# Toeplitz mixer with three inverse blocks and one gating product per half, and a multiply-and-add normalization on GpSimd

**Trace summary.** How to read it: one execution, slowest core, us unless ns; L and a number is a source line. 1 busy time by engine, 2 the same in 40 slices (tenths; PEclk the granted TensorE clock), 3 DMA queues, 4 the chain that set the end, 5 groups by cost and what they waited for, 6 DMA issues and landing times. The chain is left out here.

```text
span 2917.7 us, 56231 instructions
## 1 busy us (share of the span) xinstructions
PE 2573.9 (88%) x17848; PEld 2090.2 (72%) x17849; DVE 1356.6 (46%) x3639; ACT 958.5 (33%) x2979; POOL 678.1 (23%) x570
## 2 busy tenths in 40 slices
PE   5799999879999489998799889699995999999597
PEld 3566667769999466665688648599994777777496
DVE  5544444331111366662566730411113888887411
ACT  2211111114444233331222324144442655664032
POOL 2000000433333132220300160333331111112432
PEclk9999999869999799995899869699997999999598
DMA  5000000335222200000100030433222000001552
GB/s 139 5 0 0 0 0 3 105 129 133 34 37 36 62 1 2 2 2 1 44 0 0 4 94 0 134 95 95 36 34 62 1 0 0 0 0 37 166 153 60
DMA packets 86035, 124.49 MB, mean 43 GB/s; under 512 B 15388, under 2 KB 70691, under 8 KB 85881
## 3 DMA queue, kind: packets, MB, share of 16 engines
q1 hardware_dynamic: 62649, 93.63, 10.5%
q0 software_dynamic: 22640, 29.17, 6.2%
q10 hardware_dynamic: 640, 0.30, 0.1%
HBM read 94.26 MB, written 33.60 MB: 44 GB/s over the span
## 5 line engine op out<-in xcount | busy, mean ns | idle before, releaser
L2352 ACT ACTIVATE ffn_hid<-ffn_ph,ffn_b 128x128 f32<-128x128 f32 x872 | 320.2, 367 | 494.9 <-PE ffn_ph L2332 435.6
L2332 PEld LDWEIGHTS ffn_ph<-ffn_xbT,moe_w 128*128 128x128 f32 x3488 | 412.8, 195 | 10.9 <-issue 5.5
L2332 PE MATMUL ffn_ph<-ffn_xbT,moe_w 128*128 128x128 f32 x3488 | 413.8, 278 | 4.3 <-DVE ffn_xbT L2365 2.7
L2339 PE MATMUL ffn_py<-moe_w,ffn_hid 128*128 128x256 f32 x1744 | 394.5, 379 | 0.0
L2339 PEld LDWEIGHTS ffn_py<-moe_w,ffn_hid 128*128 128x128 f32 x1744 | 323.2, 190 | 39.0
L2301 POOL DMA_INDIRECT hd_dram<-ffn_yb,ffn_put x109 | 173.3, 1590 | 337.3 <-DVE ffn_yb L2377 337.3
L1697 ACT ACTIVATE attn_pr<-attn_sc,attn_nb 82x165 f32<-82x165 f32 (+1 forms) x512 | 198.7, 389 | 23.0 <-PE attn_pt L1611 16.7
L2373 DVE TENSOR_TENSOR ffn_ya<-ffn_py,moe_b 128x256 f32<-128x256 f32 x109 | 46.3, 425 | 328.5 <-PE ffn_py L2339 328.5
L2365 DVE COPY ffn_xbT<-ffn_pt 128x256 f32<-128x256 f32 x112 | 47.6, 425 | 323.6 <-PE ffn_pt L2323 321.3
L2292 POOL DMA_INDIRECT ffn_xb<-xnd_dram,ffn_take x115 | 120.2, 1046 | 233.1 <-DVE ffn_take L2366 194.3
L1673 POOL TENSOR_TENSOR attn_km<-attn_kT,attn3r_hm 128x1320 f32<-128x1320 f32 x32 | 75.9, 2391 | 348.5 <-DVE attn_kT L1747 348.5
(11 more groups left out here) (309 smaller groups left out, 4425.8 us busy)
## 6 DMA issues: line engine op xcount, KB each, us to landing
moe_w<-in_W_dram SPq DMA_DIRECT2D x48, 1024.0 KB, 7.8
hd_dram<-h SPq DMA_DIRECT2D x6, 720.0 KB, 4.8
xnd_dram<-layer_xn SPq DMA_DIRECT2D x6, 720.0 KB, 6.0
hd_dram<-h SPq DMA_DIRECT2D x6, 600.0 KB, 4.1
xnd_dram<-layer_xn SPq DMA_DIRECT2D x6, 600.0 KB, 4.1
moe_b<-in_b_dram SPq DMA_DIRECT2D x24, 128.0 KB, 8.4
h<-hd_dram SPq DMA_DIRECT2D x4, 720.0 KB, 7.1
out_dram<-hd_dram SPq DMA_DIRECT2D x1, 2640.0 KB, 10.4
```

What stands on the lines that cost most here:

```text
L2332: last = nc.tensor.matmul(ph[m % 4][:, 0:SB], w1[s][:, k, m * P:(m + 1) * P], xbT[:, k, :], start=(k == 0), stop=(k == KD - 1))
L2339: last = nc.tensor.matmul(py[:, 0:D], hid[:, m, :], w2[s][:, m, :], start=(m == 0), stop=(m == KF - 1))
L2352: nc.scalar.activation(hid[:, m, :], ph[m % 4][:, 0:SB], func, bias=b1[:, ds((WS * i + s) * KF + m, 1)]).then_inc(h_ready, 1)
```

**Old kernel.**

- time, median of 3 runs: 2912.66 us (2912.4 to 2915.9)
- profiled execution, its own time: 2919.47 us
- its span: 2917.7 us
- mean granted TensorE clock: 0.919
- PE busy: 2573.9 us (88%)
- DVE busy: 1356.6 us (46%)
- ACT busy: 958.5 us (33%)
- POOL busy: 678.1 us (23%)

**Task.**

```python
def _layernorm(x, axis=-1, eps=1e-05):
    m = jnp.mean(x, axis=axis, keepdims=True)
    v = jnp.var(x, axis=axis, keepdims=True)
    return (x - m) / jnp.sqrt(v + eps)

def _L0_attn_ref(x, u_w, u_b, v_w, v_b, o_w, o_b, pos_w, pos_b, lw0, lb0, ...):
    u = jax.nn.silu(x @ u_w + u_b)                       # (16, 165, 768)
    v = jax.nn.silu(x @ v_w + v_b)
    v = v.reshape(b, n, H, DH).transpose(0, 2, 1, 3)
    ...
    a = jnp.concatenate([zero, pos, zero], axis=1)       # coefficients of a causal Toeplitz matrix
    m = 2 * n
    av = jnp.fft.rfft(a, m, axis=1)
    xv = jnp.fft.rfft(v, m, axis=2)
    tv = jnp.fft.irfft(av[None] * xv, m, axis=2)[:, :, :n, :]
    out = tv.transpose(0, 2, 1, 3).reshape(b, n, H * DH)
    out = u * out
    return out @ o_w + o_b
...
h = h + _L0_attn_ref(_layernorm(h, axis=-1), ...)
h = h + _L0_ffn_ref(_layernorm(h, axis=-1), ...)
```

**Modification.** The third block of frequencies gets its two parts 64 partitions apart (rows 0 to 54 and 64 to 118 of 119, zeros between), so that the complex product of those 55 frequencies is formed on VectorE as a straight product, two crossed products that read one part and write the place of the other, and a sum. There are then three `y` blocks and three inverse matmuls per tile instead of four. The three tiles of a half share one PSUM bank and are gated in one product of 3 x 165 columns. In `project_norm` GpSimd computes x * rstd + shift instead of (x - mean) * rstd, and VectorE makes shift = -mean * rstd for a group in one more operation.

```diff
@@ -39,6 +39,8 @@
 CT = C1 // P
 NF = 330
 FA = 110
+FB = N - FA
+FH = 64 + FB
 E = 8
 FF = 1024
 KF = FF // P
@@ -171,7 +173,7 @@
         lb = r.sb("lb", [QP, 3, R])
         ow = r.sb("ow", [R, C1])
         ob = r.sb("ob", [QP, C1])
-        fm = r.sb("fm", [QP, 2, 4 * FA])
+        fm = r.sb("fm", [QP, 2, 2 * FA + 2 * FH])
         hh = r.sb("hh", [Q0, 2, R])
         sq = r.sb("sq", [Q0, 2, R])
         ss = r.sb("ss", [Q0, 2])
@@ -292,7 +294,8 @@
                 for c in range(2):
                     for j in range(4):
                         act.wait_ge(sp_done, 4 * c + j + 1)
-                        nc.scalar.activation(spec[:, j, c * HC:(c + 1) * HC], pt[j][0:FA, 0:HC], ACT.Copy).then_inc(sp_free, 1)
+                        rows = FA if j < 2 else FH
+                        nc.scalar.activation(spec[0:rows, j, c * HC:(c + 1) * HC], pt[j][0:rows, 0:HC], ACT.Copy).then_inc(sp_free, 1)
                     deviation(2 + c)
 
             @block.vector
@@ -472,8 +475,10 @@
                     for j in range(4):
                         if c:
                             pe.wait_ge(sp_free, j + 1)
+                        rows = FA if j < 2 else FH
+                        first = j * FA if j < 2 else 2 * FA + (j - 2) * FH
                         for q, (_, m) in enumerate(QT):
-                            last = nc.tensor.matmul(pt[j][0:FA, 0:HC], fm[0:m, q, j * FA:(j + 1) * FA],
+                            last = nc.tensor.matmul(pt[j][0:rows, 0:HC], fm[0:m, q, first:first + rows],
                                                     co[0:m, q, c * HC:(c + 1) * HC], start=(q == 0), stop=(q == 1))
                         last.then_inc(sp_done, 1)
 
@@ -633,11 +638,12 @@
     with Room(core, name) as r:
         mv = r.sb("mv", [TT, NT, 2])
         rstd = r.sb("rstd", [TT, NT])
+        shift = r.sb("shift", [TT, NT])
         ring = None if keep is not None else r.sb("ring", [TT, S, D])
         py = [r.ps(f"py{s}") for s in range(S)]
         tp = [r.ps(f"tp{s}") for s in range(3)]
-        y_done, added, biased, stats, aggr, var, sd, rs, xn_ready, tp_ready, xT_ready = core.sems(
-            "y_done", "added", "biased", "stats", "aggr", "var", "sd", "rs", "xn_ready", "tp_ready", "xT_ready")
+        y_done, added, biased, stats, aggr, var, sd, inverted, rs, xn_ready, tp_ready, xT_ready = core.sems(
+            "y_done", "added", "biased", "stats", "aggr", "var", "sd", "inverted", "rs", "xn_ready", "tp_ready", "xT_ready")
 
         def xn(t):
             return keep[:, t, :] if keep is not None else ring[:, t % S, :]
@@ -709,7 +715,7 @@
                         pool.wait_ge(rs, g + 1)
                     if keep is None and t >= S:
                         pool.wait_ge(tp_ready, t - S + 1)
-                    nc.gpsimd.tensor_scalar(xn(t), h[:, t, :], mv[:, t, 0:1], rstd[:, t:t + 1], ALU.subtract, ALU.mult).then_inc(xn_ready, 1)
+                    nc.gpsimd.tensor_scalar(xn(t), h[:, t, :], rstd[:, t:t + 1], shift[:, t:t + 1], ALU.mult, ALU.add).then_inc(xn_ready, 1)
 
                 if skip is not None:
                     skip.add(pool, 2)
@@ -762,7 +768,10 @@
                 def invert(g):
                     first, end = GROUPS[g]
                     dve.wait_ge(sd, g + 1)
-                    nc.vector.reciprocal(rstd[:, first:end], rstd[:, first:end]).then_inc(rs, 1)
+                    nc.vector.reciprocal(rstd[:, first:end], rstd[:, first:end]).then_inc(inverted, 1)
+                    dve.wait_ge(inverted, g + 1)
+                    nc.vector.scalar_tensor_tensor(shift[:, first:end], mv[:, first:end, 0], -1.0, rstd[:, first:end],
+                                                   ALU.mult, ALU.mult).then_inc(rs, 1)
 
                 for t in range(NT + 3):
                     if t < NT:
@@ -784,8 +793,8 @@
         self.ub = self.buffer("ub", [P, CT], a["u_b"])
         self.vw = self.buffer("vw", [P, KD, C1], columns(a["v_w"]))
         self.vb = self.buffer("vb", [QP, C1], spread(a["v_b"], QP))
-        self.fm = self.buffer("fm", [QP, 2, 3 * FA], a["dft"])
-        self.gm = self.buffer("gm", [FA, 4, N], a["idft"])
+        self.fm = self.buffer("fm", [QP, 2, 2 * FA + FH], a["dft"])
+        self.gm = self.buffer("gm", [FH, 3, N], a["idft"])
 
 
 def toeplitz_mixer(core, spec, uT, inputs):
@@ -801,10 +810,13 @@
         m2 = r.sb("m2", [FA, HC])
         m3 = r.sb("m3", [FA, HC])
         m4 = r.sb("m4", [FA, HC])
-        y = r.sb("y", [FA, 4, C1])
+        straight = r.sb("straight", [FH, HC])
+        crossed = r.sb("crossed", [FH, HC])
+        y = r.sb("y", [FH, 3, C1])
         pv = [r.ps(f"pv{j}") for j in range(2)]
         pf = [r.ps(f"pf{j}") for j in range(4)]
         pi = [r.ps(f"pi{j}") for j in range(2)]
+        cleared, = core.sems("cleared")
         (xs_ready, v_done, v_biased, v_ready, f_done, f_read, y_ready, u_done, u_ready, i_done, i_free) = core.sems(
             "xs_ready", "v_done", "v_biased", "v_ready", "f_done", "f_read", "y_ready",
             "u_done", "u_ready", "i_done", "i_free")
@@ -845,20 +857,23 @@
 
                                 pe.wait_ge(f_read, 4 * b + 2 * c + 1)
                             for j in ((0, 1), (2,))[pair]:
+                                rows = FA if j < 2 else FH
                                 for q, (_, m) in enumerate(QT):
-                                    last = nc.tensor.matmul(pf[j + c * pair][0:FA, 0:HC], fm[0:m, q, j * FA:(j + 1) * FA],
+                                    last = nc.tensor.matmul(pf[j + c * pair][0:rows, 0:HC], fm[0:m, q, j * FA:j * FA + rows],
                                                             v[0:m, q, c * HC:(c + 1) * HC], start=(q == 0), stop=(q == 1))
                             last.then_inc(f_done, 1)
 
                 def inverse(b, half):
 
                     for c in range(half * CT // 2, (half + 1) * CT // 2):
-                        pe.wait_ge(f_read, 4 * b + 2 * (c // 3) + 4)
-                        pe.wait_ge(i_free, CT * b + c + 1)
-                        for j in range(4):
-                            last = nc.tensor.matmul(pi[c % 2][:, 0:N], y[:, j, c * P:(c + 1) * P], gm[:, j, :],
-                                                    start=(j == 0), stop=(j == 3))
-                        last.then_inc(i_done, 1)
+                        pe.wait_ge(y_ready, 2 * b + c // 3 + 1)
+                        if c % 3 == 0:
+                            pe.wait_ge(i_free, 2 * b + half + 1)
+                        for j in range(3):
+                            rows = FA if j < 2 else FH
+                            last = nc.tensor.matmul(pi[half][:, c % 3 * N:(c % 3 + 1) * N], y[0:rows, j, c * P:(c + 1) * P], gm[0:rows, j, :],
+                                                    start=(j == 0), stop=(j == 2))
+                    last.then_inc(i_done, 1)
 
                 pe.wait_ge(inputs.ready, inputs.total)
                 make_v(0, 0)
@@ -886,7 +901,7 @@
                                                  ACT.Silu).then_inc(v_ready, 1)
                     for c in range(CT):
                         act.wait_ge(u_done, CT * b + c + 1)
-                        act.wait_ge(i_free, CT * b + 2)
+                        act.wait_ge(i_free, 2 * b + 2)
                         nc.scalar.activation(us[:, c, :], pv[c % 2][:, 0:N], ACT.Silu,
                                              bias=ub[:, c:c + 1]).then_inc(u_ready, 1)
 
@@ -914,26 +929,32 @@
                         cs = slice(c * HC, (c + 1) * HC)
 
                         dve.wait_ge(f_done, 4 * b + 2 * c + 1)
-                        nc.vector.tensor_tensor(m1[:, :], pf[0][0:FA, 0:HC], spec[:, 0, cs], ALU.mult)
-                        nc.vector.tensor_tensor(m2[:, :], pf[1][0:FA, 0:HC], spec[:, 1, cs], ALU.mult)
-                        nc.vector.tensor_tensor(m3[:, :], pf[1][0:FA, 0:HC], spec[:, 0, cs], ALU.mult)
-                        nc.vector.tensor_tensor(m4[:, :], pf[0][0:FA, 0:HC], spec[:, 1, cs], ALU.mult).then_inc(f_read, 1)
+                        nc.vector.tensor_tensor(m1[:, :], pf[0][0:FA, 0:HC], spec[0:FA, 0, cs], ALU.mult)
+                        nc.vector.tensor_tensor(m2[:, :], pf[1][0:FA, 0:HC], spec[0:FA, 1, cs], ALU.mult)
+                        nc.vector.tensor_tensor(m3[:, :], pf[1][0:FA, 0:HC], spec[0:FA, 0, cs], ALU.mult)
+                        nc.vector.tensor_tensor(m4[:, :], pf[0][0:FA, 0:HC], spec[0:FA, 1, cs], ALU.mult).then_inc(f_read, 1)
                         dve.wait_ge(f_read, 4 * b + 2 * c + 3)
-                        nc.vector.tensor_tensor(y[:, 0, cs], m1[:, :], m2[:, :], ALU.subtract)
-                        nc.vector.tensor_tensor(y[:, 1, cs], m3[:, :], m4[:, :], ALU.add).then_inc(y_ready, 1)
+                        nc.vector.tensor_tensor(y[0:FA, 0, cs], m1[:, :], m2[:, :], ALU.subtract)
+                        nc.vector.tensor_tensor(y[0:FA, 1, cs], m3[:, :], m4[:, :], ALU.add)
 
 
                         dve.wait_ge(f_done, 4 * b + 2 * c + 2)
```

(35 more changed lines are left out.)

**Outcome.** The edit saved 0.86% of the run time.

The kernel with the change takes 2888.56 us (median of 6 runs, 2875.33 to 2894.38); the kernel before takes 2911.55 us in the same comparison (6 runs, 2899.67 to 2915.9). The ratio of the runs is 0.9914, with a 95% interval of 0.9887 to 0.994, so the change saves about 25 us (the two medians alone differ by 23 us). The forecast was 2872 us, with a range of 2860 to 2886 us: 41 us less than before. The direction was right and the size was not.

A forecast was written before the change was run, and what follows sets the result against it. The prediction took TensorE to set the mixer's pace, and TensorE to wait behind POOL's normalization at the fused stages' ends. It summed 2912.7 - 24 (mixer) - 17 (fused stages) = 2871.7 us, say 2872, range 2860 to 2886.

The forecast's parts named there:

- The mixer's term: Mixer stage: 23 us over fifteen batches and about 1 us for the last, 24 us saved.
- Step "1.55 us per batch": Mixer batches: 1.77 us of TensorE time freed, about 0.2 us returned for gating; 23 us over fifteen batches.
- Step "the last batch gives about 1 us": Mixer's last batch: saves only about 1 us, as TensorE waits for the later spectrum.
- Step "17 us in the fused stages": Fused stages: faster POOL tiles save 2, 5, 5 and 6 us, less 1 us for VectorE's added operation.
- The rival: Mixer's cross-partition products cost 1.6 us, not 0.5; VectorE delays TensorE over 2 us per batch, about 2935 us; slower: 0.04.

The follow-up runs named there:

- run 15: Not a run's label: the text gives the standard deviation of one run's low-clock time as 15 to 16 us.

**Why the prediction was wrong.**

The forecast was 24 us from the mixer and 17 us from the fused stages, 41 us in all, 2872 us. Measured were about 25 us (ratio 0.9914). The mixer's term was too large: its stage gave 15 us. The term of the fused stages was right in size within their own windows. About 8 us more are missing between what the stages show and what the runs show. The runs point to the granted clock of TensorE, which the sum took as constant everywhere but at the stage ends, but they do not prove it.

**The main cause of the gain.** TensorE loses a quarter of the mixer's inverse transform: its busy time in the mixer fell from 382.9 to 362.0 us, and a batch from 24.53 to 23.39 us (for the busy time two traces with equal attention stages were compared). GpSimd's normalization fell from 1218 to 557 ns per tile (the forecast took 500), and the four fused stages, where TensorE waits for it, from 232.6 and 232.3 us in two traces to 214.0 and 217.1 us. With either part alone the kernel took 0.9962 and 0.9961 of the time of before, 11 us less each.

**Step "1.55 us per batch": mis-sized; it measured 1.14 us.** Over fifteen batches this is 6 us. The forecast took the 1.77 us that 12 fewer inverse passes free, less 0.2 us for the single gate. Both are right: TensorE waits 0.19 us for ScalarE behind the gate. Wrong was that VectorE, about 1.2 us later with its longer spectra, would still add the bias 0.5 us before TensorE asks for the bank. In the kernel before, VectorE's way from its first product to the bias and TensorE's next v product were these:

```profile
409.36 0.56 DVE L917 TENSOR_TENSOR mix_m<-mix_pf,mixer_spec 110x384 f32<-110x384 f32 x1 [1.70 <-PE mix_pf L849]
...
414.31 0.56 DVE L917 TENSOR_TENSOR mix_m<-mix_pf,mixer_spec 110x384 f32<-110x384 f32 x1 [1.01 <-PE mix_pf L849]
...
418.18 1.01 DVE L909 TENSOR_TENSOR mix_v<-mix_pv,mixer_vb 83x384 f32<-83x384 f32 x2
...
421.30 2.75 PE L823 MATMUL mix_pv<-mixer_vw,mix_xs 128*82 128x384 f32 x8
```

That way grew from 8.82 us (409.36 to 418.18) to 10.78 us (396.38 to 407.16), by 1.96 us and not by 1.2. The first half uses up the 1.01 us that VectorE used to idle before the second and takes 0.39 us more. The second half adds 1.57 us: two more operations at 0.47 us, and 0.63 us because five starts in a row (the products on the two partition ranges, their sum and the bias) come 0.56 to 0.69 us apart instead of 0.47. TensorE starts the next v product at 407.77 us, where its own work would have let it start at about 407.43 us (the 18 inverse passes from 404.93 us at 0.1475 us each, less the 0.16 us by which the next matmul overlapped them before): 0.34 us lost per batch. With the crossed products kept in their own partitions, one of these starts per half fell to 0.47 us and the batch from 23.39 to 23.19 us, and TensorE's wait for the bias from 0.4 to 0.2 us, which shows that this chain now holds TensorE. Of the 1.77 us, 0.34 and 0.19 are waits, 1.14 is saved, and 0.1 us is not accounted for.

**Step "the last batch gives about 1 us": wrong.** From the last batch's second forward half to the projection the old code took 12.7 us in three traces. The new code took 12.5 us in one trace, so it gave 0.2 us, and 14.1 us in two (14.0 with the products kept in their partitions), so it cost 1.3 to 1.4 us. TensorE waits there for the last spectrum, and in these three traces the clock is then at 1.2 GHz, so that the same 18 passes, which take 2.70 us elsewhere, take 4.37 to 4.47 us:

```profile
480.49 4.37 PE L874 MATMUL mix_pi<-mixer_gm,mix_y 110*128 110x165 f32 x18 [2.04 <-DVE mix_y L947]
```

In the first trace of the changed kernel the clock stayed up behind the same wait:

```profile
477.25 2.81 PE L874 MATMUL mix_pi<-mixer_gm,mix_y 110*128 110x165 f32 x18 [2.03 <-DVE mix_y L947]
```

In the kernel before, TensorE waited 0.89 us there, for a gate behind the last spectrum, and the clock stayed up:

```profile
494.12 4.75 PE L859 MATMUL mix_pi<-mixer_gm,mix_y 110*128 110x165 f32 x32 [0.89 <-DVE mixer_uT L934]
```

Low clock came at the mixer's start as well, but also in one trace of the kernel before, so that is not laid to the change. In all, the mixer stage took 395.0, 394.9 and 396.6 us with the old code and 377.6, 382.1 and 381.0 us with the new: 15 us less on average, where 24 were forecast. Of these, the fifteen batches gave 17.1 us; the last batch took back about 1 us on average, and so did the start.

**Step "17 us in the fused stages": right in size.** The forecast held that GpSimd's faster tiles would bring each of the four stages' ends forward. The stages gave 15 to 19 us in four traces with the new normalization and the reference's work. By stage they gave 1 to 3 us (2 forecast), 4 to 6 (5), 5 (6) and 3 to 6 (5). GpSimd's last group of six tiles in the first stage ends 3.7 us after its start instead of 7.23. Where one stage differs by 2.6 us between executions (42.6 and 45.2 us), the low-clock time in it differs too, 8.5 against 14.5 us.

**What was left out of the sum: the clock.** The first trace of the changed kernel lost 20 us in the last attention stage (442.8 against 423.0 us), which the change does not touch; 57.1 us of it ran at the low clock, 12.6 before. A second trace of the same kernel had 15.3 us and took 424.9 us. That loss is one of the execution, not of the change, and the two first traces alone would have told a wrong story. Over all runs something remains. The mean low-clock time, from each run's span and clock, is 450 us in 36 runs of the kernel before and 456 us in 10 runs with the change (standard deviation of one run 15 to 16 us in both). The fused stages alone should have brought it down by 12 to 19 us (95.7 and 95.2 us in two traces before, 77.1 and 84.0 us after). With the new normalization alone it is the same: the mean of 12 runs is 447 us, 3 us less than before, where the fused stages of its trace had 13 us less. A fit of span on low-clock time over all runs of all kernels here gives 0.4 us per us, so by this estimate about 20 us more low clock than expected cost about 8 us. That is the size of the gap between what the stages show (15 + 17 = 32 us) and what the runs show (means of 2909.4 and 2885.5 us, 24 us). Only some 4 us of these 20 are seen in the mixer. In which stage the rest lies stays open: the two attention stages vary from 51 to 119 us between single traces, and no run here separates them. That it is caused by the changed pattern of work, and is not the scatter of few runs, is likely by these means, but not shown.

**The rival: not borne out.** Products that read one partition range and write another were feared to cost 1.6 us; they take 0.55 us, and without the shift one start of the three came only 0.1 us sooner. What could have made the change worthless was elsewhere: with the tiles of a half put back into two banks by turns, with a gating product each, the kernel took 1.0005 of the time of before. TensorE's third inverse tile then waits 1.69 us for a gate that VectorE reaches only behind its longer spectra, and the clock falls in eight of fifteen batches. The forecast had booked the common bank as a cost of 0.2 us per batch; without it the batch takes 24.81 us instead of 23.39.

**The base.** The forecast started from 2912.66 us; 36 runs of the kernel before have a mean of 2909.4 us. This moves the forecast by 3 us and is no cause of the miss in the saving.

**What to carry to other kernels.**

When work is taken from the bounding engine and some is added to its feeder, walk the feeder's chain with start-to-start distances for the very shapes and partition ranges, because a slack of 0.5 us is smaller than the error of counting four operations. Give the bounding engine buffers for a whole group of results, so that a feeder that has fallen behind releases it once and not per tile. And compare at least two traces of each kernel before explaining a stage that the change does not touch: here the clock alone moved one stage by 18 us between two executions of the same program.

**What the runs showed of the hardware.**

- GpSimd's two-operation `tensor_scalar` on 120 x 256 fp32 takes 557 ns with multiply and add, 1218 ns with subtract and multiply, each with two values per partition. Whether the kind or the order of the operations makes the difference was not separated.
- VectorE's operations of 384 columns with no wait between them follow each other at 0.47 us, but at 0.55 to 0.58 us when one starts at partition 64 and its neighbour at 0.
- Waits of TensorE of only 1.7 to 2.0 us, in work that is otherwise over 90% busy, were often but not always followed by the 1.2 GHz level. A wait of 1.69 us in every batch brought it in eight of fifteen, and the wait in the last batch in three traces (2.04, 2.04 and 1.83 us) but not in a fourth (2.03 us). In the same traces it did not follow the waits of 0.75 us in each batch, nor one of 0.89 us. The Trainium skill, page "TensorE: Matmul & The Clock Gate", Part 1, says that the clock gate follows how busy the engine has been recently; these traces agree, with a granted clock of 0.94 in the slower batches and 0.99 in the others.
